# Layer norm rounded out of PSUM, a whole silu in the last two tiles, and work of three engines put earlier in a one-core decoder layer

## The chip, the cores and the metric

The kernel runs on one core of one Trainium2 chip. The metric is device time in microseconds (us), median of several runs. A core has five engines that work side by side and are tied together by semaphores: TensorE (PE in the profile), VectorE (DVE), ScalarE (ACT), GpSimd (POOL) and SyncE (SP), which here only issues transfers. Each takes its instructions in the order in which they are written, so an instruction that waits holds back everything behind it on its engine.

## The reference

For 8 sequences of 100 positions and width 512 the layer computes three blocks, each added to its input:

```
h = layernorm(x); g, v, d = h @ Wg.T + bg, h @ Wv.T + bv, h @ Wd.T + bd
a = 0.001 + 0.998 * sigmoid(d); s[t] = a[t] * s[t-1] + sigmoid(g[t]) * tanh(v[t]); x = x + s
q = layernorm(x) @ Wq.T; k, v = ctx @ Wk.T, ctx @ Wv.T          # ctx: (8, 722, 512)
x = x + softmax(where(mask, -inf, q @ k.T / sqrt(512))) @ v      # mask (100, 722), same for all
h = act_quant(layernorm(x))      # per row: round(h * 127/max|h|), back to scale
W' = weight_quant(W)             # sign-like weights -1, 0, 1 times mean|W|
x = x + act_quant(silu(h @ Wgate'.T) * (h @ Wup'.T)) @ Wdown'.T  # inner width 2048
```

## The kernel before, in words

Everything stays on the chip. A product that must be exact to fp32 is split: a tensor is rounded to a high part (name ending in `_hi`, written by ACT), the rest (`_lo`, by DVE or POOL) is taken by a subtraction, and PE runs three products for one (lines 630 to 632).

**Scan block.** `sru_*` go over 8 steps j: two halves of the positions times four blocks of 128 columns. For each step PE multiplies, ACT takes tanh of the three results (`sru_tanh(j)`, tiles tg, tv, td), DVE runs the scan (`sru_scan(j)`, scanT) and PE turns it back. Between those steps ACT takes absolute values of chunk c of feed-forward weight m (`weight_abs(m, c)`, line 1113, with their row sums; m = 0 w_gate, 1 w_up, 2 w_down). The table `ABS_AT` says behind which step j each stands. PE adds the sums over the partitions (L717), and `weight_scale(m)` on DVE makes the scale of the whole weight out of them.

**Attention.** The context of a batch b is read twice, as columns (`ctxT_raw`, for scores; two halves) and as rows (`ctx_raw`, for the value product `pv`). `cols_hi`/`cols_lo` and `ctx_rows_hi`/`rows_lo` split them on ACT and POOL. `q_lo(b)` on DVE splits the scaled queries (qs_lo, L1526), `y_lo` the attention's result, `scale_y` and `y_hi` on ACT come ahead of it, `xv` on PE multiplies it by the value weight. Batches 0 to 2 have whole fp32 scores.

**Feed-forward.** The 800 rows go through in seven tiles f: tile 3 (`SMALL`) has 32 rows, the others 128. For each tile DVE adds the attention (`ln3_sum`, x2), normalises (`ln3_mean`, `ln3_norm`), rounds to q3i (`ln3_round`, L1614), PE turns it (`turn_q3`, L862) and multiplies by gate and up in four columns of 512 (`gate_up(f, c)`, L885). ACT takes tanh of the gate (`tanh_gate`, L1206), DVE makes hid from it, and rounds hid to hqi (L1733 whole, L1739 a half; ACT the other half in the last two tiles). PE turns hqi (L933) and multiplies by w_down (L945; L959 in the last tile). `both(b, f)` on each engine pairs batch b with tile f = b - 2, for b = 3 to 6; the last batch and tiles 5 and 6 form the tail. There `last_gate` on DVE makes (tanh + 1) * gate, ACT copies the up product to SBUF (`copy_up`, tile ups), and POOL multiplies the two for the columns of `BY_POOL` (L620).

The engines' orders are written out by hand; there is no planner. The functions touched, and those that call them:

## Time and profile before

| | |
|---|---|
| median of 3 runs | 289.37 us (289.06 to 289.46) |
| the profiled execution | 290.31 us, of which its span 288.4 |
| PE busy | 271.7 us, 94% of the span |
| DVE, ACT, POOL busy | 216.0, 151.7 and 108.1 us |
| transfers | 46.58 MB |
| granted TensorE clock | 1.000 of full speed (2.4 GHz), the mean of the span |

The profile shows one execution, 0.94 us over the median. Its times count from the start of the span. The rows further down have a start, a duration, the engine, the line of the kernel, the operation, the tiles written and read, and in brackets the idle time of that engine just ahead with what ended it.

### The profile page before, as it was taken

To read this page: it belongs to the slowest core of one execution; us is meant where nothing else is said; L and a number is where in the kernel's file an instruction comes from. 1 tells how busy PE (TensorE), PEld (TensorE's weight loads), DVE (VectorE), ACT (ScalarE), POOL (GpSimd) and SP (SyncE) were. 2 spreads that over 40 slices of the span, in tenths; PEclk is the share of its full clock that TensorE was granted. 3 is DMA by queue.
4 is the path that set the end of the run, shared out by engine and by line. 5 is a ranking of instruction groups with operands and counts; after the bars stand their busy time and mean duration, and the time that the engine had idled before them with its cause. 6 is when DMAs were issued, how large, how long until landed. Compare 5 with 4: busy or idle time off the path is not lost.

```text
span 288.4 us, 4133 instructions
## 1 busy us (share of the span) xinstructions
PE 271.7 (94%) x1475; PEld 198.0 (69%) x1486; DVE 216.0 (75%) x470; ACT 151.7 (53%) x238; POOL 108.1 (38%) x77
## 2 busy tenths in 40 slices
PE   6999998999999998999898999999999699999985
PEld 6689997999997783536456558647757447654444
DVE  2777798988975893705799796888795888646992
ACT  1666299921784332327365744753736733715661
POOL 1107550003002000009905782594293890824530
PEclk9999999999999999999999999999999999999999
DMA  6999990088079973338453135342637210000002
GB/s 244 390 378 417 321 410 33 1 265 319 0 234 328 331 254 99 136 114 280 122 203 104 15 127 193 117 141 79 225 108 252 56 48 0 0 4 35 1 0 76
DMA packets 23411, 46.58 MB, mean 162 GB/s; under 512 B 1354, under 2 KB 9802, under 8 KB 22366
## 3 DMA queue, kind: packets, MB, share of 16 engines
q1 hardware_dynamic: 23390, 46.31, 47.6%
q8 instruction: 12, 0.20, 0.3%
q14 instruction: 9, 0.07, 0.1%
HBM read 44.66 MB, written 1.64 MB: 161 GB/s over the span
## 4 chain that ended last, share of the span: by engine, by line
PE 34%; DVE 11%; POOL 9%; DMA 4%; ACT 3%; issue 3%; ACTq 0%; DVEq 0%
PE bank L885 9%; POOL ctx_lo L581 5%; DMA wx_raw<-in_WxvT 4%; POOL ctxT_lo L572 4%; PE bank L630 4%; PE bank L632 3%; PE bank L631 3%; PE bank L945 2%; PE bank L829 2%; PE psS L795 2%; PE psS L630 2%; PE psS L631 1%; PE psS L632 1%; PE bank L959 1%; PE bank L933 1%
## 5 line engine op out<-in xcount | busy, mean ns | idle before, releaser
L572 POOL TENSOR_TENSOR ctxT_lo<-ctxT_raw,ctxT_hi 128x1448 fp32r<-128x1448 f32 (+1 forms) x10 | 33.3, 3335 | 54.6 <-ACT ctxT_hi L1151 54.6
L581 POOL TENSOR_TENSOR ctx_lo<-ctx_raw,ctx_hi 128x1536 fp32r<-128x1536 f32 (+2 forms) x17 | 41.3, 2452 | 12.5 <-ACT ctx_hi L1158 12.5
L1206 ACT ACTIVATE tt<-bank,col 128x512 f32<-128x512 f32 x23 | 15.8, 688 | 20.9 <-PE bank L885 17.7
L885 PE MATMUL bank<-w_up,h3T 128*128 128x512 bf16 x86 | 22.6, 379 | 0.1
L630 PE MATMUL bank<-hT_hi,w_lo 128*128 128x384 f32 (+1 forms) x64 | 22.5, 352 | 0.0
L885 PE MATMUL bank<-w_gate,h3T 128*128 128x512 bf16 x84 | 22.1, 379 | 0.3
L632 PE MATMUL bank<-hT_hi,w_hi 128*128 128x384 f32 (+1 forms) x64 | 22.0, 343 | 0.0
L631 PE MATMUL bank<-hT_lo,w_hi 128*128 128x384 f32 (+1 forms) x64 | 21.9, 342 | 0.0
L557 POOL TENSOR_SCALAR veps<-mv 128x3 f32<-128x3 f32 (+1 forms) x4 | 2.1, 521 | 51.4 <-DVE mv L1355 51.4
L1190 ACT ACTIVATE ys<-bank,col 100x512 f32<-100x512 f32 x8 | 5.5, 686 | 26.5 <-PE bank L632 21.4
L565 POOL TENSOR_TENSOR w_lo<-w_raw,w_hi 128x512 fp32r<-128x512 f32 x9 | 12.4, 1405 | 17.2 <-ACT w_hi L1091 17.2
L945 PE MATMUL bank<-w_down,hidT 128*128 128x512 bf16 x75 | 17.5, 379 | 1.1 <-ACT hidT L1233 0.9
L1158 ACT ACTIVATE ctx_hi<-ctx_raw 128x1536 fp32r<-128x1536 f32 (+2 forms) x18 | 18.0, 1061 | 0.0
L630 PE MATMUL bank<-ctx_hi,PT_lo 128*100 128x512 f32 (+1 forms) x36 | 15.2, 422 | 1.5 <-POOL ctx_lo L581 1.5
L1151 ACT ACTIVATE ctxT_hi<-ctxT_raw 128x1448 fp32r<-128x1448 f32 (+1 forms) x10 | 14.1, 1410 | 4.1 <-DMA ctxT_raw<-in_ctx_cols 4.1
L885 PEld LDWEIGHTS bank<-w_gate,h3T 128*128 128x128 bf16 x88 | 8.2, 98 | 10.8 <-DVE hid L1641 1.0
L885 PEld LDWEIGHTS bank<-w_up,h3T 128*128 128x128 bf16 x88 | 8.6, 98 | 10.1
L630 PE MATMUL psS<-ctxT_hi,qs_lo 128*100 128x362 f32 (+1 forms) x40 | 14.5, 363 | 0.8 <-POOL ctxT_lo L572 0.8
L1540 DVE TENSOR_TENSOR yT_lo<-bank,yT_hi 128x400 fp32r<-128x400 f32 (+6 forms) x14 | 5.9, 420 | 11.9 <-ACT yT_hi L1197 11.9
L631 PE MATMUL bank<-ctx_lo,PT_hi 128*100 128x512 f32 (+1 forms) x36 | 14.2, 394 | 0.0
L632 PE MATMUL bank<-ctx_hi,PT_hi 128*100 128x512 f32 (+1 forms) x36 | 14.2, 393 | 0.0
L945 PEld LDWEIGHTS bank<-w_down,hidT 128*128 128x128 bf16 x80 | 7.4, 98 | 8.8 <-issue 1.2
...
## 6 DMA issues: line engine op xcount, KB each, us to landing
...
raw<-in_w_gateT SPq DMA_DIRECT2D x1, 4096.0 KB, 20.5
raw<-in_w_downT SPq DMA_DIRECT2D x1, 4096.0 KB, 14.7
...
```

The costliest lines, as they stand in the source:

```text
L565: pool.tensor_tensor(w_lo[:, i, :, cols_of(e)], w_raw[:, i, :, cols_of(e)], as_f32(w_hi[:, i, :, cols_of(e)]), ALU.subtract).then_inc(w_re ...
L572: pool.tensor_tensor(ctxT_lo[:, :, t0:t1], ctxT_raw[:, :, t0:t1], as_f32(ctxT_hi[:, :, t0:t1]), ALU.subtract).then_inc(ctxT_ready[hf], 1)
L581: pool.tensor_tensor(ctx_lo[par][0:r, j0:j1, :], ctx_raw[par][0:r, j0:j1, :], as_f32(ctx_hi[0:r, j0:j1, :]), ALU.subtract).then_inc(ctx_re ...
L630: pe.matmul(dst, w_lo, x_hi, start=start, stop=False)
L631: pe.matmul(dst, w_hi, x_lo, start=False, stop=False)
L632: return pe.matmul(dst, w_hi, x_hi, start=False, stop=stop)
L885: mm = pe.matmul(gu_bank(f, c)[i][0:n, :], h3T[f % 2][:, k, 0:n], w[:, k, c * 512:(c + 1) * 512], start=(k == 0), stop=(k == KD - 1))
L945: mm = pe.matmul(to[0:n, :], hidT[:, i, 0:n], w_down[:, i, :], start=(i == 0), stop=(i == KI - 1))
L1151: act.activation(ctxT_hi[:, :, t0:t1], ctxT_raw[:, :, t0:t1], ACT.Copy).then_inc(ctxT_hi_ready[hf], 1)
L1158: act.activation(ctx_hi[0:r, j0:j1, :], ctx_raw[b % 2][0:r, j0:j1, :], ACT.Copy).then_inc(ctx_hi_ready, 1)
L1206: act.activation(tt[c % 2][:, :], gu_bank(f, c)[0], ACT.Tanh, scale=sg[par]).then_inc(t_ready, NC if f == SMALL else 1)
L1540: dve.tensor_tensor(in_groups(yT_lo[t % 2], t, cols), for_groups(psT[:, 0:KD * S].rearrange("p (k s) -> p k s", k=KD)[:, :, here], t), as_ ...
```

## The change

**Weights.** One `weight_abs` of w_gate moves to step 0. `weight_sum`, the first instruction of `weight_scale` until now, is a function of its own; for m = 0 it stands ahead of scan 2.

**Third batch.** On ACT `scale_y(0)` stands ahead of the rounding of the value weight (wx_hi), `cols_hi(3, 0)` ahead of `scale_y(1)`, and `ctx_rows_hi(2, (1, 2))` ahead of `p_hi(2)`; POOL takes two parts of the rows ahead of `ln3_rstd(0)`. DVE's `q_lo(4)` moves behind `y_lo(2, 1)`.

**Layer norm.** `ln3_sum` writes x2 to PSUM and takes the row's maximum in the same instruction. Mean, minimum and the rounding read it there; the largest magnitude comes from maximum, minimum and mean, so the rounding needs no reciprocal root (`rstd`), which is waited for only at `fac`. A new ACT instruction, `copy_x2`, brings x2 to SBUF; gate and up of the tile wait for it, as its bank is used again.

**Small tile.** In `both(5, 3)` ACT's `cols_hi(7, 0)` comes right behind the tanh instead of behind `copy_hid_small`; in `both(6, 4)` PE finishes the scores before `turn_q3`.

**Tail.** ACT writes silu of the gate itself (`silu_gate`); DVE's `last_gate` is gone. POOL has six products instead of seven, DVE multiplies columns 2 and 3 of the last tile, and hqi of tile 5 is rounded whole by DVE. PE turns tile 5 ahead of the last `gate_up(6, 3)`, and splits `down(5)` around the turning of tile 6.

The diff, cut to its core:

```diff
-    ABS_AT = {1: [(0, 0), (0, 1)], 2: [(0, 3), (1, 0), (1, 1)], 3: [(1, 2), (1, 3)]}
+    ABS_AT = {0: [(0, 0)], 1: [(0, 1), (0, 3)], 2: [(1, 0), (1, 1)], 3: [(1, 2), (1, 3)]}
...
-        LN3 = 9
...
+        LN3 = 10
...
-        BY_POOL = [(NT - 2, 0), (NT - 2, 1), (NT - 2, 2), (NT - 2, 3), (NT - 1, 0), (NT - 1, 1), (NT - 1, 2)]
+        BY_POOL = [(NT - 2, 0), (NT - 2, 1), (NT - 2, 2), (NT - 2, 3), (NT - 1, 0), (NT - 1, 1)]
...
-        def h3_bank(f):
...
-            return bank[0] if f == NT - 1 else bank[2]
+        def x2_bank(f):
...
+            return bank[0] if f == NT - 1 else bank[4] if f == 0 else bank[2]
...
-            rows_lo(2, 0, (0,))
+            rows_lo(2, 0, (0, 1))
             ln3_rstd(0)
-            rows_lo(2, 0, (1, 2))
+            rows_lo(2, 0, (2,))
...
                     pe.wait_ge(h3T_ready, f + 1)
+                    pe.wait_ge(x2_copied, f + 1)
...
-                pe.wait_ge(*((hqi_ready_a, f - NT + 3) if half == 1 and f >= NT - 2 else (hqi_ready, f + 1)))
+                pe.wait_ge(*((hqi_ready_a, 1) if half == 1 and f == NT - 1 else (hqi_ready, f + 1)))
...
-                scores(b + 1, 0, 0, KD - 1)
-                turn_q3(f, True)
-                scores(b + 1, 0, KD - 1, KD)
                 if f - 1 == SMALL:
+                    scores(b + 1, 0)
+                    turn_q3(f, True)
                     sum_groups(bank[3])
+                else:
+                    scores(b + 1, 0, 0, KD - 1)
+                    turn_q3(f, True)
+                    scores(b + 1, 0, KD - 1, KD)
...
-            for c in range(NC):
+            for c in range(NC - 1):
                 gate_up(last, c)
             turn_hid(f, 0, psY)
             turn_hid(f, 1, psT)
+            gate_up(last, NC - 1)
             pe.wait_ge(up_copied, 6)
-            down(f, bank[4])
+            down(f, bank[4], 0, KI - 2)
             turn_hid(last, 0, bank[3])
+            down(f, bank[4], KI - 2, KI)
             turn_hid(last, 1, psT)
-            pe.wait_ge(up_copied, 7)
+            pe.wait_ge(hid_ready, NC * f + 1)
...
+            def silu_gate(f, c, par):
...
+                act.wait_ge(gate_mm, NC * f + c + 1)
+                act.activation((hid_last if f == NT - 1 else hid)[0:n, c * 512:(c + 1) * 512], gu_bank(f, c)[0][0:n, :], ACT.Silu,
+                               scale=sg[par][0:n, :]).then_inc(pg_ready, 1)
...
+            def copy_x2(f):
...
+                act.wait_ge(q3_ready, f + 1)
+                if f >= SMALL:
+                    act.wait_ge(res_ready, (2, 1, 4, 5)[f - SMALL])
+                act.activation(x2_of(f)[:, :], x2_bank(f), ACT.Copy).then_inc(x2_copied, 1)
...
                     q_hi(b + 2)
+                copy_x2(f)
                 cols_hi(b + 1, 1)
                 for c in range(1 if f == SMALL else NC):
                     tanh_gate(f, c, f % 2)
                 if f == SMALL:
+                    cols_hi(b + 2, 0)
                     scale_y(b)
                     round_small()
                     y_hi(b)
                     copy_hid_small(bank[3])
-                    cols_hi(b + 2, 0)
                     softmax(b + 1)
                     return
...
+            scale_y(0, first=True)
             act.wait_ge(xv_in, 16)
             act.activation(wx_hi[:, :, :], wx_raw[:, :, :], ACT.Copy).then_inc(wx_hi_ready, 1)
-            scale_y(0, first=True)
...
             q_hi(3)
+            cols_hi(3, 0)
             scale_y(1)
-            cols_hi(3, 0)
             y_hi(1)
             ctx_rows_hi(2, (0,))
             softmax(2)
+            ctx_rows_hi(2, (1, 2))
             p_hi(2)
-            ctx_rows_hi(2, (1, 2))
             q_hi(4)
+            copy_x2(0)
             cols_hi(3, 1)
             scale_y(2)
...
             copy_hid(f - 1, 1, psT)
+            copy_x2(f)
             scale_y(b)
             y_hi(b)
+            act.activation(spare[:, :], eps[:, :], ACT.Silu).then_inc(passed_a, 1)
             for c in range(NC):
-                tanh_gate(f, c, f % 2)
+                if c == NC - 1:
+                    copy_x2(last)
+                silu_gate(f, c, f % 2)
                 copy_up(c)
-            for c in range(NC - 1):
-                tanh_gate(last, c, last % 2)
+            for c in range(NC - 2):
+                silu_gate(last, c, last % 2)
                 copy_up(NC + c)
-            round_second(f, hid)
-            tanh_gate(last, NC - 1, last % 2)
+            silu_gate(last, NC - 2, last % 2)
             copy_hid(f, 0, psY)
+            silu_gate(last, NC - 1, last % 2)
...
-            def weight_scale(m):
+            def weight_sum(m):
                 dve.wait_ge(wall_ready, m + 1)
                 dve.tensor_reduce(wtot[:, m:m + 1], wall[m], AX.X, ALU.add).then_inc(wstep, 1)
+            def weight_scale(m):
                 dve.wait_ge(wstep, 3 * m + 1)
...
                 if j == 4:
+                    weight_sum(1)
                     weight_scale(1)
+                if j == 2:
+                    weight_sum(0)
                 sru_scan(j)
...
-                dve.tensor_tensor(x2_of(f)[0:n, :], psY[0:n, :], x1[0:n, f, :], ALU.add).then_inc(x2_ready, 1)
+                dve.sem_inc(passed, 1)
+                dve.tensor_tensor_reduce(out=x2_bank(f)[0:n, :], in0=psY[0:n, :], in1=x1[0:n, f, :], scale=1.0, scalar=-3e38,
+                                         op0=ALU.add, op1=ALU.max, accum_out=top[0:n, :]).then_inc(x2_ready, 1)
...
-                dve.bn_stats(stats[0:n, 0, :], x2_of(f)[0:n, :]).then_inc(ln3_step, 1)
+                dve.bn_stats(stats[0:n, 0, :], x2_bank(f)[0:n, :]).then_inc(ln3_step, 1)
...
-                ln3_norm(f, par)
+                ln3_reach(f, par)
...
+            def ln3_reach(f, par):
...
-                dve.tensor_scalar(h3[0:n, :], x2_of(f)[0:n, :], mv[0:n, 0, 0:1], rstd[0:n, 0:1],
-                                  ALU.subtract, ALU.mult).then_inc(ln3_step, 1)
+                dve.tensor_reduce(low[0:n, :], x2_bank(f)[0:n, :], AX.X, ALU.min).then_inc(ln3_step, 1)
+                dve.wait_ge(mv3_ready, f + 1)
+                dve.tensor_scalar(above[0:n, :], top[0:n, :], mv[0:n, 0, 0:1], CLIP_EPS * LN_EPS ** 0.5,
+                                  ALU.subtract, ALU.max).then_inc(ln3_step, 1)
+                dve.wait_ge(ln3_step, n0 + 2)
+                dve.tensor_scalar(below[0:n, :], low[0:n, :], mv[0:n, 0, 0:1], -1.0, ALU.subtract, ALU.mult).then_inc(ln3_step, 1)
+                dve.wait_ge(ln3_step, n0 + 4)
+                dve.tensor_scalar(am[0:n, :], above[0:n, :], below[0:n, :], None, ALU.max).then_inc(ln3_step, 1)
...
-                dve.tensor_reduce(am[0:n, :], h3[0:n, :], AX.X, ALU.max, apply_absolute_value=True).then_inc(ln3_step, 1)
...
-                dve.tensor_scalar(q3i[0:n, :], h3[0:n, :], s127[0:n, :], None, ALU.mult).then_inc(q3_ready, 1)
-                dve.tensor_scalar(fac[0:n, :], am[0:n, :], 1.0 / 127.0, None, ALU.mult).then_inc(ln3_step, 1)
-                dve.wait_ge(ln3_step, n0 + 7)
+                dve.tensor_scalar(q3i[0:n, :], x2_bank(f)[0:n, :], mv[0:n, 0, 0:1], s127[0:n, :], ALU.subtract, ALU.mult).then_inc(q3_ready, 1)
+                dve.wait_ge(rstd3_ready, f + 1)
+                dve.tensor_scalar(fac[0:n, :], am[0:n, :], rstd[0:n, 0:1], 1.0 / 127.0, ALU.mult, ALU.mult).then_inc(ln3_step, 1)
...
+                if f >= NT - 2:
+                    dve.tensor_scalar(sg[par][0:n, :], fac[0:n, :], winv[0:n, 0:1], None, ALU.mult).then_inc(sg_ready, 1)
+                    dve.tensor_scalar(cf[par][0:n, :], fac[0:n, :], winv[0:n, 1:2], None, ALU.mult).then_inc(ln3_step, 2)
+                    return
...
+            def last_product(c):
...
+                hc = hid_last[0:n, c * 512:(c + 1) * 512]
+                dve.wait_ge(pg_ready, NC * f + c + 1)
+                dve.wait_ge(up_mm, NC * f + c + 1)
+                dve.tensor_tensor(hc, hc, gu_bank(f, c)[1][0:n, :], ALU.mult).then_inc(hid_ready, 1)
...
-                if last:
-                    dve.wait_ge(hqi_ready_a, 1)
...
+                dve.wait_ge(x2_copied, f + 1)
...
-            q_lo(4)
             hidden(0, 0)
             y_lo(2, 0)
             hidden(0, 1)
             y_lo(2, 1)
+            q_lo(4)
...
-            last_gate(f, 0)
-            ln3_norm(last, last % 2)
-            last_gate(f, 1)
-            ln3_round(last, last % 2)
+            ln3_quant(last, last % 2)
             copy_q3(last)
-            last_gate(f, 2)
-            last_max(0)
-            last_gate(f, 3)
-            last_max(1)
-            last_gate(last, 0)
-            last_max(2)
-            last_max(3)
-            hidden_scale(f, f % 2)
-            round_first(f, hid)
-            down_scale(f, f % 2)
-            last_gate(last, 1)
-            last_gate(last, 2)
+            for i in range(NC):
+                last_max(i)
+            quant_hidden(f, f % 2)
             last_max(4)
-            last_gate(last, 3)
+            last_product(NC - 2)
             last_max(5)
-            c, n = NC - 1, ROWS[last]
-            hc = hid_last[0:n, c * 512:(c + 1) * 512]
-            dve.wait_ge(pg_ready, NC * last + c + 1)
-            dve.wait_ge(up_mm, NC * last + c + 1)
-            dve.tensor_tensor(hc, hc, gu_bank(last, c)[1][0:n, :], ALU.mult).then_inc(hid_ready, 1)
-            last_max(6)
-            dve.wait_ge(hid_ready, NC * f + 1)
-            dve.tensor_reduce(hm4_last[0:n, c:c + 1], hc, AX.X, ALU.max, apply_absolute_value=True).then_inc(max_last_ready, 1)
+            last_product_max(NC - 2)
+            last_product(NC - 1)
+            last_product_max(NC - 1)
+            n = ROWS[last]
```

ACT in the scan block, before: w_hi are the scan weights' high parts of block 2, then steps 1 and 2.

```order
L1091 ACTIVATE w_hi<-w_raw 128x4x128 x3
L1102 ACTIVATE tg<-bank,bias 128x384
L1102 ACTIVATE tv<-bank,bias 128x384
L1102 ACTIVATE td<-bank,bias 128x384
L1076 ACTIVATE hT_hi_61<-bank 128x4x32
L1076 ACTIVATE hT_hi_61<-bank 128x4x128
L1091 ACTIVATE w_hi<-w_raw 128x4x128 x3
L1113 ACTIVATE w_gate,wsum<-raw_49 128x2048 x2
```

The same place in the changed kernel:

```order
L1103 ACTIVATE w_hi<-w_raw 128x4x128 x3
L1125 ACTIVATE w_gate,wsum<-raw_49 128x2048
L1114 ACTIVATE tg<-bank,bias 128x384
L1114 ACTIVATE tv<-bank,bias 128x384
L1114 ACTIVATE td<-bank,bias 128x384
L1088 ACTIVATE hT_hi_61<-bank 128x4x32
L1088 ACTIVATE hT_hi_61<-bank 128x4x128
L1103 ACTIVATE w_hi<-w_raw 128x4x128 x3
L1125 ACTIVATE w_gate,wsum<-raw_49 128x2048 x2
```

One absolute-value instruction, which reads the whole transfer of w_gate (raw), now stands ahead of the tanh of step 1.

ACT around the small tile, before: ctxT_hi 128x4x362 is `cols_hi(7, 0)`, ys and yT_hi belong to batch 5, hqi, hidT to tile 3.

```order
L1206 ACTIVATE tt_105<-bank,col 128x512
L1190 ACTIVATE ys<-bank,col 100x512
L1241 ACTIVATE hqi<-hid,col 128x512
L1197 ACTIVATE yT_hi_95<-bank 128x4x44
L1197 ACTIVATE yT_hi_96<-bank 128x4x56
L1245 ACTIVATE hidT<-bank 128x512
L1151 ACTIVATE ctxT_hi<-ctxT_raw 128x4x362
```

The same place in the changed kernel:

```order
L1237 ACTIVATE x_101<-bank 128x512
L1163 ACTIVATE ctxT_hi<-ctxT_raw 128x4x360
L1218 ACTIVATE tt_105<-bank,col 128x512
L1163 ACTIVATE ctxT_hi<-ctxT_raw 128x4x362
L1202 ACTIVATE ys<-bank,col 100x512
L1272 ACTIVATE hqi<-hid,col 128x512
L1209 ACTIVATE yT_hi_95<-bank 128x4x44
```

The columns' high part went ahead of five instructions, and x_101, the copy of x2, is new.

DVE in the tail, before: hid and hqi belong to tile 5, hid_last to tile 6; col holds maxima and scales.

```order
L1691 SCALAR_TENSOR_TENSOR hid_last<-tt_105,psS 128x512
L1702 TENSOR_REDUCE col<-hid 128x1 x2
L1712 TENSOR_REDUCE col<-col 128x1
L1715 TENSOR_SCALAR col<-col 128x1
L1717 RECIPROCAL col<-col 128x1
L1724 TENSOR_SCALAR col<-col 128x1
L1739 TENSOR_SCALAR hqi<-hid,col 128x1024
L1743 TENSOR_SCALAR col<-col,winv 128x1
L1691 SCALAR_TENSOR_TENSOR hid_last<-tt_106,bank 128x512
L1691 SCALAR_TENSOR_TENSOR hid_last<-tt_105,bank 128x512
```

The same place in the changed kernel:

```order
L1741 TENSOR_REDUCE col<-hid 128x1 x4
L1765 TENSOR_REDUCE col<-col 128x1
L1768 TENSOR_SCALAR col<-col 128x1
L1770 RECIPROCAL col<-col 128x1
L1774 TENSOR_SCALAR col<-col 128x1
L1783 TENSOR_SCALAR hqi<-hid,col 128x2048
L1793 TENSOR_SCALAR col<-col,winv 128x1
L1738 TENSOR_REDUCE col<-hid_last 128x1
L1750 TENSOR_TENSOR hid_last<-hid_last,bank 128x512
```

The gate products are gone from DVE, and the rounding of tile 5 covers 2048 elements of a row instead of 1024.

## Rows read from the trace of the kernel before

**Rows 1.** Waits of PE over the whole span: in total, times, longest (us).

```profile
PE bank L862 <- DVE q3i L1614: 2.3, 2, 1.8
...
PE bank L842 <- ACT ys L1190: 1.9, 3, 1.4
...
PE bank L717 <- ACT w_gate L1113: 1.3, 1, 1.3
```

**Rows 2.** Waits of PE from 125 to 145 us.

```profile
PE bank L630 <- POOL ctx_lo L581: 1.3, 2, 0.7
PE bank L630 <- DVE yT_lo L1540: 0.3, 1, 0.3
```

**Rows 3.** SP, its timeline from 10 to 20 us: start, duration.

```profile
13.83 0.64 SPq L470 DMA_DIRECT2D raw<-in_w_gateT  x1
```

**Rows 4.** DMA issues of the page: size, us from issue to landing.

```profile
raw<-in_w_gateT SPq DMA_DIRECT2D x1, 4096.0 KB, 20.5
```

**Rows 5.** ACT, timeline from 25 to 47 us.

```profile
34.28 0.58 ACT L1102 ACTIVATE tg<-bank,bias 128x384 f32<-128x384 f32 x1 [5.85 <-DVE scanT L1404]
...
37.90 1.93 ACT L1113 ACTIVATE w_gate<-raw 128x2048 bf16<-128x2048 f32 x1
```

**Rows 6.** DVE, timeline from 33 to 74 us.

```profile
46.78 0.17 DVE L1432 TENSOR_REDUCE wtot<-bank 128x1 f32<-128x4 f32 x1 [0.38 <-PE bank L717]
...
59.30 0.16 DVE L1432 TENSOR_REDUCE wtot<-bank 128x1 f32<-128x4 f32 x1 [0.84 <-PE bank L717]
...
70.89 0.25 DVE L1411 TENSOR_SCALAR scanT<-scanT 128x96 f32<-128x96 f32 x1
```

**Rows 7.** DVE, timeline from 114 to 120 us.

```profile
115.27 2.29 DVE L1816 TENSOR_TENSOR wx_lo<-wx_raw,wx_hi 128x2048 fp32r<-128x2048 f32 x1 [4.89 <-ACT wx_hi L1304]
...
118.21 0.54 DVE L1552 CUSTOM_DVE_ANT_0 sm<-psS,maskbias 100x362 f32<-100x362 f32 x1
```

**Rows 8.** PE, timeline from 114 to 120 us.

```profile
118.90 1.43 PE L795 MATMUL psS<-ctxT_raw,qT 128*100 128x362 f32 x4
```

**Rows 9.** POOL, timeline from 120 to 150 us.

```profile
130.45 3.31 POOL L572 TENSOR_TENSOR ctxT_lo<-ctxT_raw,ctxT_hi 128x1448 fp32r<-128x1448 f32 x1 [40.62 <-ACT ctxT_hi L1151]
...
141.56 3.25 POOL L572 TENSOR_TENSOR ctxT_lo<-ctxT_raw,ctxT_hi 128x1440 fp32r<-128x1440 f32 x1
```

**Rows 10.** DVE, timeline from 120 to 160 us.

```profile
143.09 2.15 DVE L1526 TENSOR_TENSOR qs_lo<-qT,qs_hi 128x400 fp32r<-128x400 f32 x1
```

**Rows 11.** A group of the page: count, busy, mean ns, idle before it.

```profile
L1206 ACT ACTIVATE tt<-bank,col 128x512 f32<-128x512 f32 x23 | 15.8, 688 | 20.9 <-PE bank L885 17.7
```

**Rows 12.** The tile ctxT_raw from 205 to 216 us: its issue, and landing.

```profile
L483 SPq DMA_DIRECT2D ctxT_raw<-in_ctx_cols x1: 368/368/368, 210.6 to 210.6; - x1
...
DMA to landing us min/median/max: 4.3/4.3/4.3
```

**Rows 13.** POOL, timeline from 203 to 232 us.

```profile
207.66 5.85 POOL L581 TENSOR_TENSOR ctx_lo<-ctx_raw,ctx_hi 128x1536 fp32r<-128x1536 f32 x2 [1.02 <-ACT ctx_hi L1158]
...
222.16 3.29 POOL L572 TENSOR_TENSOR ctxT_lo<-ctxT_raw,ctxT_hi 128x1448 fp32r<-128x1448 f32 x1 [4.95 <-ACT ctxT_hi L1151]
```

**Rows 14.** DVE, timeline from 205 to 236 us.

```profile
211.32 2.73 DVE L1776 TENSOR_TENSOR ctx_lo<-ctx_raw,ctx_hi 82x512 fp32r<-82x512 f32 x1
...
218.40 0.55 DVE L1526 TENSOR_TENSOR qs_lo<-qT,qs_hi 128x400 fp32r<-128x400 f32 x1
```

**Rows 15.** PE, timeline from 214 to 232 us.

```profile
220.00 0.50 PE L630 MATMUL bank<-wx_hi,yT_lo 128*128 128x512 f32 x1
```

**Rows 16.** The tile hqi: ns min/median/max, first and last start.

```profile
L1733 DVE TENSOR_SCALAR hqi<-hid,col x4: 1286/1632/1983, 154.8 to 241.6; 128x2048 int16<-128x2048 f32 x4
```

**Rows 17.** POOL, timeline from 256 to 289 us.

```profile
268.85 2.51 POOL L620 TENSOR_TENSOR hid<-hid,ups 128x512 f32<-128x512 f32 x2 [2.33 <-ACT ups L1216]
```

**Rows 18.** DVE, timeline from 258 to 289 us.

```profile
273.26 0.75 DVE L1739 TENSOR_SCALAR hqi<-hid,col 128x1024 int16<-128x1024 f32 x1
...
279.86 0.75 DVE L1739 TENSOR_SCALAR hqi<-hid_last,col 128x1024 int16<-128x1024 f32 x1
```

More of the change, by code:

```diff
@@ L94, in decoder_layer @@
         am, ra, s127, fac, cf0, hm, ha, hr, hsc = (col[:, i:i + 1] for i in range(5, 14))
+        top, low, above, below = (col[:, i:i + 1] for i in range(28, 32))
         sg, cf, fo = ([col[:, i:i + 1], col[:, i + 1:i + 2]] for i in (14, 16, 18))
@@ L1227, in copy_hid @@
                 n = ROWS[f]
-                if half == 0 and f > 0:
+                if half == 0 and 0 < f < NT - 1:
                     act.wait_ge(down_mm, f)
```

43 lines of the change are left out of this document (22 added, 21 removed).

## The prediction

> **What bounds the kernel now.** I read the waits of PE first. PE is busy nearly throughout, so only what fills one of its few gaps, or makes a new one, moves the end. The reader is to see which gaps there are [rows 1]: 2.3 us for q3i (one of 1.8), 1.9 for ys in three, 1.3 for w_gate; and around 130 us 1.3 for ctx_lo and 0.3 for yT_lo [rows 2]. The change aims at most of them, 7.1 us in sum. So the second reading, the timelines of ACT, DVE and POOL around each gap, asks what is late next once it is filled. In the tail the last thing PE waits for is DVE's second rounding, which starts at 279.86 and takes 0.75 [rows 18].
>
> All terms are made against the profiled execution, 290.31 us (span 288.4 and 1.91 around it), 0.94 over the median of the runs. Minus is time gained.
>
> **The weights, +0.6.** The gap of 1.3 for w_gate [rows 1] goes, since the sums are ready earlier. But the moved instruction needs the transfer of w_gate: issued at 13.83 [rows 3], landing 20.5 later [rows 4], so at 34.33. ACT gets to it early: it has been idle for 5.85 when step 1's tanh starts at 34.28 [rows 5], hence since 28.43. It now stands and waits until 34.33, works 1.93 [rows 5], and the tanh that could start at 34.28 starts at about 36.25. Behind it on ACT are the tanh of step 1, two row parts, the next scan weights and the other absolute values; DVE waits for these tanh, PE for the scan. So a delay of 34.33 + 1.93 - 34.28, about 1.97, enters the chain. What takes it up again lies on DVE: the wait and the sum at 46.78 leave the place between scan 2 and the scale (0.38 + 0.17 = 0.55), and the wait of 0.84 at 59.30 for PE [rows 6] shrinks by as much as DVE comes later. 1.97 - 0.55 - 0.84 = 0.58. The last scan that PE turns in this block ends on DVE at 70.89 + 0.25 = 71.14 [rows 6], with no idle time of DVE left to take more. Bounds: nothing of the delay passes and DVE's own relief counts (-0.2, estimated as under half of 0.55), or all of it passes (+1.97). I take +0.6, the sum of the rows.
>
> **ys ahead of the value weight, -0.1.** The gap of 1.4 [rows 1] goes. ACT's rounding of the weight is then later, and DVE's wx_lo behind it too (115.27, 2.29 long), and in DVE's order the score maximum at 118.21, 0.54 long, stands behind wx_lo [rows 7]. It ends at 118.75, and PE takes the next batch's scores into that bank at 118.90 [rows 8]: 0.15 of slack is all that can be had. Bounds: 0.7 worse (ACT's ys delays wx_hi by one instruction of 0.69 [rows 11]) to 0.15 better; I take -0.1, the nearer.
>
> **Third batch, -1.0.** POOL had stood idle for 40.62 when the columns' high part came, and started at 130.45 [rows 9], so whatever ACT gains POOL gains. The waits of PE for ctx_lo (1.3) and yT_lo (0.3) [rows 2] go: 1.6 sooner at the first gate product. q_lo(4) at 143.09 took 2.15 [rows 10]; the same operation took 0.55 elsewhere [rows 14]. It ran against POOL's 141.56 + 3.25 = 144.81 [rows 9] and is 0.43 longer than that overlap of 1.72. Moved behind the second product it costs 0.55 there, so of the 1.6 some 1.0 is left at the third product, from which DVE's maxima, the softmax of batch 3 and the rounding of hid follow. Bounds: 0 (another transfer is late) and -1.6.
>
> **Layer norm, tiles 1 to 3, nothing.** DVE reads the row more often but no longer waits for rstd, and loses one pass over it. The new copy_x2 is one ACT operation of about 0.69 by the nearest row, and ACT idles 20.9 in front of its 23 tanh [rows 11], for gate products that PE has not made; PE meanwhile finishes a quarter of the scores. With that cover gone, each tile would lose up to 0.69.
>
> **Small tile, nothing, out of two large halves.** Of the wait of 1.8 for tile 4's q3i [rows 1] I take 1.2 as gained: the rounding is no longer behind rstd, PE finishes the scores first, and their columns are ready earlier. The rest is DVE's own chain. Against it: the columns of batch 7 are issued at 210.6 and land 4.3 later [rows 12], at 214.9. ACT now splits them at once; POOL, which has been working since 207.66 and then idles 4.95 ahead of 222.16 [rows 13], starts at about 217.25 and ends at 220.55 (3.29 long [rows 13]). In that time falls DVE's q_lo(7) at 218.40, 0.55 long [rows 14]. What such a pair does is seen at 211.32: DVE's ctx_lo, a subtraction of like size, took 2.73 and ended (214.05) just after POOL's operation (207.66 + 5.85 = 213.51) [rows 13, 14]. So q_lo(7) ends near 221.0, the split of y behind it 0.35 later, and xv(4), which PE had started at 220.00 [rows 15], starts at about 221.4: +1.4. With the gain of 1.2, about 0. Bounds: -1.2 and +1.4.
> By the Trainium skill, page "SBUF — State Buffer", section "Who interferes with whom", a VectorE instruction with two SBUF inputs and a GpSimd one that reads SBUF exclude each other for the whole instruction, and the one that started first decides. The row of 2.73 agrees: the end follows POOL's end. If the two shared the port instead at half speed each, q_lo(7) would take 1.1, its end come 0.55 late, and the term would be about -0.7 rather than 0.
>
> **Tail, +0.2.** ACT's silu removes tanh, DVE's products and their hand-over ahead of POOL, which idled 2.33 ahead of its third product at 268.85 [rows 17]. The fourth product and its maximum come about 1.4 sooner, so the rounding of tile 5 starts near 271.85 instead of 273.26 [rows 18]. It is now 2048 wide: 1.29 alone, up to 1.98 in the rows where POOL works beside it [rows 16]. Here POOL's last two products, 1.26 each (2.51 for two [rows 17]), fall into it: between 1.29 and 1.29 + 1.26 = 2.55, I take 2.5. It ends at 273.15 or 274.35, PE waits for it with the last gate product still to come, and through that product, its maximum and the scale the second rounding starts at 279.0 to 279.9, against 279.86 [rows 18]. PE's rest is the same work, in another order. The spare activation that calls silu first, ahead of the tail's gates, lies in ACT's idle time there, as the tanh did [rows 11]; it costs nothing, or 0.69 if ACT were late. Bounds -0.5 and +0.3, taken near the upper end since the pair of engines does meet.
>
> **Sum.** +0.6 - 0.1 - 1.0 + 0 + 0.2 = -0.3: 290.0 as profiled, 289.07 from the median of 289.37. I call 0.2% (0.58 us) what a measurement can tell, so no change is 288.79 to 289.95, and the forecast is no change: 289.1.
>
> **Rivals.**
> - *The engines do not meet.* POOL's split and q_lo(7) miss each other by a few tenths (ACT a little later, or DVE a little earlier), and the rounding in the tail runs alone. For it: q_lo takes 0.55 whenever POOL is idle [rows 14], and an earlier start of all by 1.0 shifts the two engines unlike. Against: POOL's 3.29 is a wide target. Time: the small tile gives -1.2, the tail -0.5 instead of +0.2: 289.07 - 1.2 - 0.7 = 287.2.
> - *ACT's wait for the weights costs nothing*, because PE is ahead of DVE by enough work in the scan block or the transfer lands sooner. For it: PE's gap of 1.3 is given back there. Against: DVE had no idle time left at 70.89 [rows 6]. Time: -0.2 in place of +0.6, 288.3.
> - *Slower: ACT's wait passes through whole.* Place: ACT at step 1; mechanism: the queue of ACT holds tanh, row parts and scan weights behind a transfer that lands at 34.33. The two cushions on DVE fail if ACT's later absolute values are late as well, so that the sum at 59.30 still waits its 0.84. Price 1.97 instead of 0.6: 290.4. It decides, with all else as forecast, from a cost of 1.5.
>
> **How the numbers follow.** Forecast 0.42 (own range 288.5 to 289.9: most of it no change, 0.31, with 0.09 faster and 0.02 slower). No meeting 0.25, all faster. Weights free 0.11 (0.07 faster, 0.04 no change). Wait passes through 0.22 (0.19 slower, 0.03 no change). Together faster 0.41, no change 0.38, slower 0.21. The range takes in the first rival at its low end and the last at its high end: 287.0 to 290.6.
>
> **What would show it.** Weights: in ACT's timeline an idle stretch that ends at 34.3 with the transfer as releaser, tanh of step 1 at about 36.25, the last scan about 0.6 late, no wait of PE for w_gate. Third batch: no waits for ctx_lo before the first gate product, q_lo(4) at about 0.55, the first rounding of hid 1.0 sooner against the scan's end. Small tile: q_lo(7) above 2 us ending with POOL's split, and a wait of PE for yT_lo ahead of xv(4). Tail: rounding of tile 5 at 1.3 or 2.5, no wait of PE for ACT's silu beyond it. The prediction is wrong if tanh of step 1 does not move, if q_lo(7) takes 0.55, or if PE waits in every tile for copy_x2.

## The result, and the profile after

The changed kernel takes 286.71 us (median of 4 runs, 286.62 to 286.76), the kernel before 289.41 beside it: ratio 0.991, 95% interval 0.9896 to 0.9924. The forecast was 289.1 with a range of 287.0 to 290.6. The kernel is faster by 2.7 us, which the forecast called no change, and lies 0.3 under the range. Two later sets, on two chips, gave 286.82 (ratio 0.9907, 0.9894 to 0.992) and 286.66 (0.9902, 0.9882 to 0.9922).

The waits of PE after, as in [rows 1] (in total, times, longest), without the first, a wait of 2.2 at the start of the span that stands in both kernels:

```profile
PE psS L634 <- issue: 1.1, 1, 1.1
PE psS L799 <- DVE col L1595: 1.0, 1, 1.0
PE psS L634 <- POOL ctxT_lo L576: 0.9, 1, 0.9
PE bank L699 <- DVE x L1462: 0.7, 1, 0.7
```

The waits for q3i, ctx_lo and w_gate are gone, and in their place stand one of 1.0 for DVE's score maximum (col) and one of 1.1 ahead of the scores in the pair of batch 6 and tile 4. The wait for ys, 1.9 before, is left with 0.5; but a second profile of the kernel before (first experiment) has no more than that either:

```profile
PE bank L842 <- ACT ys L1190: 0.5, 2, 0.3
```

Where the time went is read best by cutting each span at instructions that every kernel here has: the first tanh of the scan block, scan 5 on DVE, PE's turning of the probabilities of batch 1 and of batch 3, PE's sums of the small tile (`sum_groups`, just ahead of tile 4's gate), the first gate product of tile 6, DVE's second rounding in the tail, the end. The profile of the kernel before that was shown is not a typical one, so the second one stands beside it. Lengths of the stages in us:

| stage | before, shown | before, second | after | after less second | predicted |
|---|---|---|---|---|---|
| to the first tanh | 23.73 | 23.86 | 24.15 | +0.29 | 0 |
| scan block to scan 5 (weights) | 46.10 | 46.08 | 46.04 | -0.04 | +0.6 |
| to the turning of batch 1 (ys, value weight) | 51.56 | 50.11 | 50.85 | +0.74 | -0.1 |
| to the turning of batch 3 (third batch, q_lo) | 33.70 | 33.71 | 32.44 | -1.27 | -1.0 |
| to the sums of the small tile (tiles 1 to 3) | 74.90 | 74.84 | 73.68 | -1.16 | 0 |
| to the first gate of tile 6 | 38.24 | 38.25 | 38.51 | +0.26 | 0 |
| tail to the second rounding | 11.63 | 11.62 | 10.41 | -1.21 | +0.2 with the next |
| to the end of the span | 8.54 | 8.53 | 8.72 | +0.19 | |
| span | 288.40 | 287.00 | 284.80 | -2.20 | -0.3 |

The stages add up to 2.20, the medians differ by 2.7: the second profile belongs to a run of 288.89, 0.5 under the median of 289.41.

Scan block: ACT and DVE of the kernel after, against [rows 5, 6].

```profile
34.28 1.91 ACT L1125 ACTIVATE w_gate<-raw 128x2048 bf16<-128x2048 f32 x1 [5.66 <-DMA raw<-in_w_gateT]
...
36.19 0.56 ACT L1114 ACTIVATE tg<-bank,bias 128x384 f32<-128x384 f32 x1
```

```profile
46.14 0.16 DVE L1470 TENSOR_REDUCE wtot<-bank 128x1 f32<-128x4 f32 x1 [0.22 <-PE bank L721]
...
59.67 0.15 DVE L1470 TENSOR_REDUCE wtot<-bank 128x1 f32<-128x4 f32 x1
...
70.19 1.02 DVE L1442 TENSOR_TENSOR_SCAN scanT<-td,tg 128x416 f32<-128x416 f32 x1
```

The wait for the transfer and the tanh at 36.2 came as predicted, and the two cushions, the places on DVE where the prediction saw the delay taken up again, did so: against the second profile, from the first tanh on, scan 2 is 1.59 late, scan 3 0.90 and scan 4 not at all, and the second sum waits no longer.

Small tile: POOL and DVE of the kernel after, against [rows 13, 14], with one more row of the kernel before (first).

```profile
211.11 2.40 POOL L581 TENSOR_TENSOR ctx_lo<-ctx_raw,ctx_hi 128x1024 fp32r<-128x1024 f32 x1
```

```profile
206.11 3.53 POOL L585 TENSOR_TENSOR ctx_lo<-ctx_raw,ctx_hi 128x1536 fp32r<-128x1536 f32 x1 [0.79 <-ACT ctx_hi L1170]
209.58 2.88 POOL L585 TENSOR_TENSOR ctx_lo<-ctx_raw,ctx_hi 128x1024 fp32r<-128x1024 f32 x1
212.41 3.28 POOL L576 TENSOR_TENSOR ctxT_lo<-ctxT_raw,ctxT_hi 128x1440 fp32r<-128x1440 f32 x1
215.64 3.65 POOL L576 TENSOR_TENSOR ctxT_lo<-ctxT_raw,ctxT_hi 128x1448 fp32r<-128x1448 f32 x1
```

```profile
209.29 0.89 DVE L1827 TENSOR_TENSOR ctx_lo<-ctx_raw,ctx_hi 82x512 fp32r<-82x512 f32 x1
...
215.22 0.91 DVE L1569 TENSOR_TENSOR qs_lo<-qT,qs_hi 128x400 fp32r<-128x400 f32 x1
```

POOL does its operations back to back, in pairs; the moment between the two of a pair is called the seam here. Before, POOL's second operation on ctx_lo started at 211.11, DVE's ctx_lo came 0.21 behind that seam, 3.66 behind the pair's start (211.32 - 207.66), and stood until the operation ended (2.73 [rows 14]). Now it comes 0.29 ahead of the seam, 3.18 behind the pair's start (209.29 - 206.11), goes in there and takes 0.89, and POOL's second operation takes 2.88 for 2.40. q_lo(7) starts at 215.22, not at 218.4, again ahead of a seam (215.64), and takes 0.91; POOL's operation behind it takes 3.65 for the 3.29 of [rows 13].

Tail: DVE and POOL of the kernel after, against [rows 17, 18].

```profile
269.27 1.43 DVE L1783 TENSOR_SCALAR hqi<-hid,col 128x2048 int16<-128x2048 f32 x1
...
276.08 0.75 DVE L1789 TENSOR_SCALAR hqi<-hid_last,col 128x1024 int16<-128x1024 f32 x1
```

```profile
268.35 1.27 POOL L624 TENSOR_TENSOR hid_last<-hid_last,ups 128x512 f32<-128x512 f32 x1 [0.72 <-ACT ups L1247]
270.08 1.75 POOL L624 TENSOR_TENSOR hid_last<-hid_last,ups 128x512 f32<-128x512 f32 x1 [0.46 <-ACT ups L1247]
```

The whole rounding takes 1.43, not 2.5. POOL's product that starts inside it is the one that is held (1.75 for 1.27). DVE pays little for the product that POOL is still at: 0.35 of it is left, and the rounding takes 0.14 more than the 1.29 that it takes alone. It is so in the kernel before, where one of the roundings of 1.98 [rows 16] starts with 0.89 of POOL's operation left and takes 0.69 more (DVE, then POOL):

```profile
174.16 1.98 DVE L1733 TENSOR_SCALAR hqi<-hid,col 128x2048 int16<-128x2048 f32 x1
```

```profile
171.75 3.30 POOL L572 TENSOR_TENSOR ctxT_lo<-ctxT_raw,ctxT_hi 128x1448 fp32r<-128x1448 f32 x1 [1.21 <-ACT ctxT_hi L1151]
```

### The profile page after: what moved, and what is told of

Same layout as the page of the kernel before. It is cut to its first block, busy times and chain, and to the rows that moved or that the text cites. A ratio compares the mean times of both kernels' runs of the same rounds, so it can differ in the third digit from the quotient of the medians.

```text
span 284.8 us, 4154 instructions
## 1 busy us (share of the span) xinstructions
PE 271.3 (95%) x1474; PEld 197.7 (69%) x1486; DVE 206.7 (73%) x475; ACT 155.3 (55%) x245; POOL 107.9 (38%) x76
## 4 chain that ended last, share of the span: by engine, by line
PE 56%; DVE 18%; DMA 7%; POOL 5%; SPq 4%; ACT 4%; issue 4%; DVEq 0%
PE bank L890 12%; PE bank L634 8%; DMA raw<-in_w_gateT 7%; PE bank L636 7%; PE bank L635 7%; PE bank L833 4%; POOL ctx_lo L585 3%; PE bank L951 3%; PE psS L799 2%; PE psS L634 2%; PE psS L635 2%; PE psS L636 2%; DVE w_gate L1483 2%; DVE scanT L1442 1%; PE bank L939 1%
## 5 line engine op out<-in xcount | busy, mean ns | idle before, releaser
L1218 ACT ACTIVATE tt<-bank,col 128x512 f32<-128x512 f32 x17 | 11.6, 685 | 12.8 <-PE bank L890 11.7
L1683 DVE SCALAR_TENSOR_TENSOR hid<-tt,bank 128x512 f32<-128x512 f32 x16 | 10.9, 683 | 4.2 <-ACT tt L1218 4.0
```

The source lines that it names most:

```text
L1218: act.activation(tt[c % 2][:, :], gu_bank(f, c)[0], ACT.Tanh, scale=sg[par]).then_inc(t_ready, NC if f == SMALL else 1)
```

## The experiments

The first is the kernel before and one is the changed kernel, both without an edit; all others are edits of the changed kernel, with the name in brackets by which the last part refers to them. A stage's length below is from the same cuts.

**The kernel before, once more.** No edit. 

> The kernel before, unchanged, profiled a second time. Theory: the first profile of it stands 0.94 us above its median because the transfer of the value weight (wx_raw) landed late, at 113.33 instead of the 112.4 at which it lands in the changed kernel's profile, and the whole of PE waits for it there. Then this profile has wx_hi start at about 112.4, time about 289.4 and the same distances elsewhere. Rival: the excess lies elsewhere (spread over the span); then wx_hi starts at 113.3 again, also at about 289.4.

It took 288.89. ACT, then DVE, of this second profile:

```profile
111.98 1.91 ACT L1304 ACTIVATE wx_hi<-wx_raw 128x2048 fp32r<-128x2048 f32 x1 [4.42 <-DMA wx_raw<-in_WxvT]
```

```profile
113.93 2.29 DVE L1816 TENSOR_TENSOR wx_lo<-wx_raw,wx_hi 128x2048 fp32r<-128x2048 f32 x1 [3.40 <-ACT wx_hi L1304]
```

The low part, 115.27 in [rows 7], starts 1.34 sooner, because the transfer landed at 111.98; the other stages agree within 0.13. (The run of this profile is itself 0.25 under the 289.14 of the nine others beside it.) The excess of the first profile was this landing.

**Weights as before (x_noweights).**

```diff
-    ABS_AT = {0: [(0, 0)], 1: [(0, 1), (0, 3)], 2: [(1, 0), (1, 1)], 3: [(1, 2), (1, 3)]}
+    ABS_AT = {1: [(0, 0), (0, 1)], 2: [(0, 3), (1, 0), (1, 1)], 3: [(1, 2), (1, 3)]}
...
-                if j == 2:
-
-                    weight_sum(0)
                 sru_scan(j)
...
                 if j == 2:
+                    weight_sum(0)
                     weight_scale(0)
```

> The changed kernel with the weight sums as before (first absolute value behind step 1, the total behind scan 2). By the prediction's term (+0.6) it is 0.4 to 0.6 us faster than the changed kernel's 286.71: 286.1 to 286.3. Rival: the delay of the scan block is swallowed where PE waits for the value weight's low part at 118 us; then 286.6 to 286.8, with the last scan 0.3 us earlier and the scores of batch 2 no earlier.

286.72, ratio 0.9912 (0.9897 to 0.9928): not to be told from the changed kernel. The scan stage is 46.08, against 46.04 after, so in this pair of profiles the term is 0 and nothing has to be swallowed later; the rival's reason was wrong, its number right.

**ys behind the value weight again (x_noys).**

```diff
-            scale_y(0, first=True)
             act.wait_ge(xv_in, 16)
             act.activation(wx_hi[:, :, :], wx_raw[:, :, :], ACT.Copy).then_inc(wx_hi_ready, 1)
+            scale_y(0, first=True)
```

> The changed kernel with scale_y(0) behind the rounding of the value weight again. By the prediction's term (-0.1) 286.8. Rival 1: the two profiles' 0.70 is B's gain, so 287.4. Rival 2: with the transfer landing at 112.4 the rounding of the weight would start at once and ys only follow, so DVE's low part of the weight comes 0.5 us sooner and the kernel is faster, 286.2.

286.19, ratio 0.9895 (0.9882 to 0.9909): rival 2. ACT of the changed kernel, then of this one:

```profile
112.40 0.69 ACT L1202 ACTIVATE ys<-bank,col 100x512 f32<-100x512 f32 x1 [4.63 <-PE bank L833]
112.98 1.90 ACT L1337 ACTIVATE wx_hi<-wx_raw 128x2048 fp32r<-128x2048 f32 x1
```

```profile
112.63 1.91 ACT L1336 ACTIVATE wx_hi<-wx_raw 128x2048 fp32r<-128x2048 f32 x1 [4.77 <-DMA wx_raw<-in_WxvT]
114.45 0.67 ACT L1202 ACTIVATE ys<-bank,col 100x512 f32<-100x512 f32 x1
```

The stage is 50.42 against 50.85: by 0.43 this part of the change is a loss, since wx_lo and the score maximum behind it on DVE are what PE waits for (1.0 for L1595 above; that wait is gone here).

**Rounding of tile 5 split again (x_split).** DVE rounds 1024 columns, ACT the others behind its silu of column 2; the wait of the last scale for ACT's half is back.

```diff
             silu_gate(last, NC - 2, last % 2)
+            round_second(f, hid)
...
-            quant_hidden(f, f % 2)
+            hidden_scale(f, f % 2)
+            round_first(f, hid)
+            down_scale(f, f % 2)
```

> The changed kernel with the rounding of tile 5 split again between DVE and ACT (1024 columns each). By the prediction (the whole rounding on DVE costs up to 1.8 us against 0.75) it is faster by up to 0.4: 286.3. Rival: DVE took the port first and needed only 1.43, while ACT's half would stand behind its silu and end about 0.6 us later than DVE's whole: 286.9 to 287.3.

287.29, ratio 0.9932 (0.9919 to 0.9944): the rival. ACT, then PE, of this kernel:

```profile
270.81 1.14 ACT L1254 ACTIVATE hqi<-hid,col 128x1024 int16<-128x1024 f32 x1
```

```profile
272.00 0.62 PE L939 MATMUL bank<-ident_b,hqi 128*128 128x128 bf16 x8 [0.51 <-ACT hqi L1254]
```

ACT's half starts 1.56 after the scale is there (269.25); the tail stage is 11.10 against 10.41. DVE's half ends just behind the start of POOL's second product, and that product takes its 1.27 again:

```profile
269.29 0.90 DVE L1793 TENSOR_SCALAR hqi<-hid,col 128x1024 int16<-128x1024 f32 x1
```

```profile
270.10 1.27 POOL L624 TENSOR_TENSOR hid_last<-hid_last,ups 128x512 f32<-128x512 f32 x1 [0.46 <-ACT ups L1247]
```

**The changed kernel again (after_again, after_third).** No edit; twice, with the sets that follow. 

> The changed kernel, unchanged, on the chip of the three that follow, so that they can be set against it. 286.6 to 286.8 if before is 289.1 to 289.4. It also tells whether the weights' old order (286.72 on the other chip) differs at all: at a ratio to before of 0.9907 the old order was 0.25 slower, at 0.9916 it was the same.

286.82 (286.12 to 287.51). In its profiled run, 287.51, ACT reads:

```profile
35.06 1.91 ACT L1125 ACTIVATE w_gate<-raw 128x2048 bf16<-128x2048 f32 x1 [6.34 <-DMA raw<-in_w_gateT]
```

The transfer lands 0.78 later than in the other run, and the scan stage is 46.82, by as much longer: beyond the cushions it passes through whole. Set against the kernel before, this set (0.9907) and the weights' old order (0.9912) have intervals that overlap, so the medians cannot tell the two orders apart. 

> The changed kernel on the chip of these two, to set them against it: 286.1 to 287.5 as before, with the runs late where the transfer of w_gate lands late.

 That set gave 286.66 (286.21 to 286.9).

**q_lo(4) ahead of the products again (x_noqlo).** The move of q_lo(4) is undone. 

> The changed kernel with q_lo(4) ahead of hidden(0,0) again. By the prediction's theory of the two engines it starts at 141.1, when POOL's split of the columns (3.25) has just begun, takes over 3 us, and the first product of tile 0 starts at about 144.5 instead of 142.7: turn_p(3) about 1.0 to 1.5 late, 287.6 to 288.1. Rival: DVE gets in first, q_lo takes 0.6 in DVE's idle time of 1.51 there: 286.2, since 0.5 goes from between the second and the third product.

286.35, ratio 0.991 (0.9894 to 0.9925): no slower by the median, and its five other runs took 286.12 to 286.91; but its profiled run took 287.70. POOL and DVE of that run:

```profile
140.90 3.24 POOL L576 TENSOR_TENSOR ctxT_lo<-ctxT_raw,ctxT_hi 128x1440 fp32r<-128x1440 f32 x1 [1.69 <-ACT ctxT_hi L1163]
```

```profile
140.92 3.66 DVE L1569 TENSOR_TENSOR qs_lo<-qT,qs_hi 128x400 fp32r<-128x400 f32 x1
```

POOL was 0.02 ahead, DVE stood until it ended, and the stage was 33.52 against 32.44. That DVE gets in first in the unprofiled runs would explain their times, but no profile of one shows it: what the move of q_lo(4) is worth stays open.

**Third batch's columns and rows in the old order (x_nothird).** ACT's cols_hi(3,0), ctx_rows_hi(2) and POOL's rows_lo(2) go back. 

> The changed kernel with the third batch's columns and rows in the old order on ACT and POOL (cols_hi(3,0), ctx_rows_hi(2), rows_lo(2)), q_lo(4) left where it is. By the prediction, PE waits again 1.3 for ctx_lo and 0.3 for yT_lo, and loses most of it: 287.7 to 288.2. Rival: DVE's chain of products sets turn_p(3) anyway, so that only 0.5 or less comes back: 286.8 to 287.2.

288.36, ratio 0.9971 (0.996 to 0.9982): 1.5 lost, a little more than was expected; the stage is 34.10, and PE waits again 1.3 for ctx_lo.

**Columns of batch 7 late again (x_nocols).** ACT's cols_hi(7,0) goes back behind copy_hid_small. 

> The changed kernel with cols_hi(7,0) behind copy_hid_small again. POOL then splits these columns at about 220.8 to 224.1, and PE, which waits for DVE's PT_lo until 224.65 now, hardly notices: 286.6 to 286.9. Rival 1 (the small tile's gain is this move): 287.1 to 287.5. Rival 2 (the move costs through the meeting of the two engines, as predicted): faster, 285.7 or less.

286.51, ratio 0.9908 (0.9895 to 0.9921): no difference. The move that the prediction weighed most in this stage neither gains nor costs.

**q_lo(7) made late (x_lateqlo).**

```diff
                     quant_small(f, f % 2)
+                    for i in range(2):
+                        dve.tensor_reduce(held[:, i:i + 1], hid[:, 0:512], AX.X, ALU.max)
                     q_lo(b + 2)
```

> The changed kernel with two extra row maxima (results unused) on DVE ahead of q_lo(7), so that it comes 1.3 us later, about 216.5, when POOL's second split (from about 216.0) has started. Theory of the meeting (the prediction's step for the small tile, which the changed kernel escaped because its q_lo came at 215.2): q_lo(7) is held until POOL ends at about 219.3, the split of y comes 1.9 late, xv(4) starts at about 220.4 instead of 218.4, and 1 to 2 us are lost: 287.8 to 288.8. Rival: the two do not exclude each other, q_lo takes 0.55 to 0.9 and ends before the split of y at 218.0: 286.7 to 286.9.

287.84, ratio 0.9956 (0.9943 to 0.997): about 1.1 lost. POOL and DVE:

```profile
212.50 6.56 POOL L577 TENSOR_TENSOR ctxT_lo<-ctxT_raw,ctxT_hi 128x1440 fp32r<-128x1440 f32 x2
```

```profile
216.60 2.88 DVE L1570 TENSOR_TENSOR qs_lo<-qT,qs_hi 128x400 fp32r<-128x400 f32 x1
```

With 1.26 us of work ahead of it q_lo falls behind the start of POOL's second operation and ends (219.48) after POOL's end (219.06); PE waits 1.1 for yT_lo. The predicted meeting exists; the changed kernel passes it by.

**The tail of before (x_oldtail).** Tanh, last_gate, seven products on POOL, the split rounding and PE's order of before, on the new layer norm. 

> The changed kernel with the tail of before (tanh and DVE's gate products, seven products on POOL, tile 5's rounding split, turning after the last gate), its layer norm still out of PSUM. By the milestones of the two profiles the new tail is worth 1.2: 287.8 to 288.1. By the prediction's term (+0.2, the new tail a loss) it would be 286.5.

287.41, ratio 0.9944 (0.9931 to 0.9956): the new tail is worth 0.6 to 0.75 by the medians, less than expected. From the first gate of tile 6 to the second rounding this kernel takes 11.63, the kernel before 11.62, the changed one 10.41; 0.2 to 0.3 comes back in the last stage. By these stages the tail is worth 0.9 to 1.0; in the profiled runs 0.3 of that is offset ahead of the tail, whose first gate of tile 6 comes at 265.36 here and at 265.67 in the changed kernel.

**q3i behind rstd again (x_rstd).**

```diff
                 dve.wait_ge(ln3_step, n0 + 7)
+                dve.wait_ge(rstd3_ready, f + 1)
                 if f > 0:
                     dve.wait_ge(q3_turned, f)
```

> The changed kernel with the wait for rstd ahead of the rounding q3i again, all else as changed. Theory: what the small tile's stage gained (about 0.9 to 1.2 between xv(4) and the last tile) is that q3i of tile 4 no longer waits for POOL; then rstd at 224.64 would hold q3i back little (q3i starts at 226.06 in the changed kernel, after rstd is done), and nothing changes: 286.7. The gain would then be the passes over the row that DVE saves and PE's order. Rival: POOL's rstd is late where its queue is full, and 0.4 to 0.8 is lost: 287.1 to 287.5.

286.22, ratio 0.9899 (0.9885 to 0.9912): no loss. That the rounding no longer names rstd is not by itself the gain. In tile 0 DVE does wait for it, and the third batch's stage is 32.43 all the same:

```profile
138.08 0.81 DVE L1657 TENSOR_SCALAR q3i<-bank,mv,col 128x512 int16<-128x512 f32 x1 [0.43 <-POOL rstd L593]
```

The stage to the sums of the small tile is even shorter here, 73.24 against 73.68. DVE's mean of tile 4 is two instructions, and between them DVE stands still for 0.50 in the changed kernel and for 0.14 here (first the changed kernel, then this one):

```profile
222.37 0.70 DVE L1623 BATCH_NORM_STATS2 stats<-bank 128x6 f32<-128x512 f32 x1
223.57 0.18 DVE L1626 BATCH_NORM_AGGREGATE mv<-stats 128x2 f32<-128x6 f32 x1 [0.50 <-DVE stats L1623]
```

```profile
222.14 0.70 DVE L1623 BATCH_NORM_STATS2 stats<-bank 128x6 f32<-128x512 f32 x1
222.98 0.18 DVE L1626 BATCH_NORM_AGGREGATE mv<-stats 128x2 f32<-128x6 f32 x1
```

The pause is 0.49 or 0.50 in eleven profiles, and 0.14 to 0.16 in both of the kernel before and in x_rstd, x_lateqlo, x_oldln and x_best, whose edits add, drop or move DVE's instructions there or ahead; x_noweights and x_noqlo, which only move some far ahead of it, keep 0.49 and 0.50. Nothing here shows its cause.

**The layer norm of before (x_oldln).** x2 to SBUF, normalised, rounding from that, no copy_x2; every move and the tail kept. 

> The changed kernel with the layer norm of before (x2 to SBUF, normalised, largest magnitude of that, rounding behind rstd, no copy_x2), all its moves and its tail kept. Theory: the gain of about 1.2 between the turning of batch 3 and tile 4's sums is this, since PE waited 1.8 for tile 4's q3i in the kernel before and not at all in the changed one, and 0.4 at tile 3: 287.6 to 288.2, with PE waiting 0.8 or more for q3i of tile 4. Rival: PE's new order (scores whole, then the turning) did it, and 0.3 or less comes back: 286.8 to 287.1.

289.73, ratio 1.0014 (0.9999 to 1.0029): the whole gain is gone, 1.5 more than the worst that was expected. DVE and the waits of PE:

```profile
211.48 2.73 DVE L1811 TENSOR_TENSOR ctx_lo<-ctx_raw,ctx_hi 82x512 fp32r<-82x512 f32 x1
...
218.57 2.68 DVE L1554 TENSOR_TENSOR qs_lo<-qT,qs_hi 128x400 fp32r<-128x400 f32 x1
```

```profile
PE bank L866 <- DVE q3i L1642: 2.6, 3, 1.4
...
PE bank L634 <- DVE yT_lo L1568: 1.3, 1, 1.3
```

This is the prediction's small tile to the letter: q_lo at 218.57, 2.68 long, xv(4) held 1.3. And in the third batch's stage (33.91) the old rounding takes 1.47, more than the 1.27 gained there, since the normalising, with four more instructions between it and the rounding, stands behind POOL's rstd, which the moves had pushed behind two parts of the rows:

```profile
138.54 0.81 DVE L1623 TENSOR_SCALAR bank<-x,mv,rstd 128x512 f32<-128x512 f32 x1 [2.13 <-POOL rstd L593]
```

**PE's old order in tile 4 (x_peorder).** The last quarter of the scores goes back behind the turning of q3i. 

> The changed kernel with PE's old order in the pair of batch 6 and tile 4: the last quarter of the scores behind the turning of q3i. If the shorter layer norm made the gain, q3i is there in time either way and PE only swaps two pieces: 286.6 to 286.9. Rival, that order made it: 0.5 (the quarter of the scores) to 1.0 slower, 287.2 to 287.8.

287.29, ratio 0.9928 (0.9908 to 0.9948), against 286.66 on the same chip: 0.6 lost, the rival's lower end. PE waits 0.6 for q3i there and has the quarter still to do behind it. Of this stage's 1.16 somewhat under half (0.49: 74.17 against 73.68) hangs on PE's order, and all of it on the layer norm (75.22): the two are needed together.

**A faster version (x_best).** Weights and ys as before, and in tile 4 PT_lo ahead of the mean:

```diff
-                ln3_stats(f, f % 2)
-                p_lo(b)
+                if f - 1 == SMALL:
+                    ln3_sum(f, f % 2)
+                    p_lo(b)
+                    ln3_mean(f, f % 2)
+                else:
+                    ln3_stats(f, f % 2)
+                    p_lo(b)
```

> The changed kernel with the old order of the weight sums, ys behind the rounding of the value weight again, and in tile 4 DVE's PT_lo ahead of the mean, because PE waits 1.11 for it at 224.65. Of ys 0.5 is to be had (286.2), of PT_lo 0 to 0.4, of the weights nothing on the mean: 285.8 to 286.2. Rival: PT_lo ahead delays q3i by its 0.87, and PE waits there instead: 286.4 to 286.8.

285.70, ratio 0.9881 (0.9868 to 0.9895): faster than both kernels, 1.0 less than the changed one. The stage with ys gives 0.57 of it (50.28), the small tile's 0.30 (73.38). PE no longer waits 1.1 at the scores but 0.9 for q3i behind them, so q3i decides, and the 0.30 is not shown to be PT_lo's: DVE's pause ahead of q3i is the short one here, as in x_rstd, which leaves PT_lo where it was and has 73.24.

## Why the prediction was wrong

Forecast and table lie 1.90 apart (-0.3 and -2.20). Two steps make most of it, the small tile (1.16) and the tail (1.22 with the last stage); the others partly cancel.

- *Small tile, "nothing, out of two large halves"*: the step that failed first. The half gained was about right (1.2 predicted, 1.16 measured over the stage). The half lost did not take place, because the step left q_lo(7) at its old time, 218.40, while it let everything else come earlier. The layer norm's shorter way put DVE 0.48 further ahead of POOL in this tile (3.18 for 3.66 behind the pair's start; 3.66 again with the old layer norm), where 0.2 were enough for ctx_lo to slip in at POOL's seam; of the 1.8 saved there q_lo(7) kept 1.2 (5.93 behind ctx_lo's start instead of 7.08), and so came ahead of POOL's second operation. x_oldln and x_lateqlo show the other outcome at the predicted price: xv(4) held 1.3 and 1.1, against +1.4. In x_lateqlo the stage is 0.9 longer (74.56), although DVE's pause in tile 4 is 0.36 shorter there.
- *Tail, "+0.2"*: the start of the rounding was right (271.85 predicted; 269.27 measured, on a kernel that was 2.56 ahead of the first profile at the first gate of tile 6). The step "between 1.29 and 2.55, I take 2.5" failed: it took 1.43. It assumed that DVE waits for a whole POOL product. In fact the first product had 0.35 left, which cost DVE 0.14, and the second had to wait for DVE. The rows of 1.98 that the step quotes [rows 16] could have said so, since DVE paid there for the 0.89 that POOL had left and not for a whole operation. The term does not follow from its own times either: 279.0 to 279.9 against 279.86 gives -0.86 to +0.04, not -0.5 to +0.3. Measured is -1.21, with 0.19 given back in the last stage. x_split shows that the whole rounding is worth 0.69 of it; what of the new tail gives the rest was not separated. The activation that calls silu ahead of time, for which 0 or 0.69 was allowed, brought a table load of 1.28 (ACT_TABLE_LOAD at 254.76), in ACT's idle time.
- *Layer norm, "nothing"*: counted by PE's waits in tiles 1 to 3 alone. x_oldln shows that the gain of the third batch and of the small tile rest on it: the moves put POOL's rstd later, and a layer norm whose first pass over x2 waits for rstd cannot bear that; one that needs it no sooner than the rounding, its last pass, can (x_rstd). I had priced the parts one by one, each on the kernel before. The stage to the first gate of tile 6, 0.26 longer, is 38.32 in x_oldln, so about 0.2 of that is a cost of the new layer norm that the prediction did not have.
- *Weights, +0.6*: measured 0 in these profiles. The delay at the tanh came, and the cushions took all of it, 1.6 where the prediction counted 0.55 + 0.84. How much is left depends on when the transfer lands: in all thirteen profiles with the moved instruction the stage is 35.9 longer than the time from the first tanh to the landing. That time is 10.13 here and 9.92 to 10.93 over the thirteen, and so the stage is 45.83 to 46.82, 46.22 in the mean; with the old order it is 46.07 to 46.10 in four profiles. The prediction's landing, 10.60 behind the first tanh (34.33 - 23.73), would have cost 0.4. The sum was right as a mechanism; in the mean the move is a small loss, 0.14.
- *ys, -0.1*: the stage measured +0.74, the upper bound that I gave (0.7). Both the slack of 0.15 and the gap of 1.4 that the move was to fill were read from a profile in which the transfer was late; with its usual landing there is no such gap, and ACT's ys stands in the way of the rounding. x_noys gives 0.43 of the 0.74 back; the other 0.31 goes with the landing of the value weight, which counted from scan 5 comes 0.31 later in its profile (112.63) than in the second one of the kernel before (111.98).
- *Third batch, -1.0*: right, -1.27. It needs the row order (1.66 is lost without it) and the new layer norm (1.47); without q_lo's move 1.08 is lost in the one profile, in which POOL comes first.

The first rival, that the engines do not meet (287.2, chance 0.25), was nearest, and right that DVE is not held for long. Its reason holds in part: the engines do meet in both places, but at the end of a POOL operation, so that q_lo(7) takes 0.91 and the rounding 1.43. That its total against the first profile, -2.2, is also the table's is luck: its +0.6 for the weights, -0.1 for ys and -0.5 for the tail were each off by 0.5 or more, in both directions.

The Trainium skill, page "SBUF — State Buffer", section "Who interferes with whom", says that the one that issues first keeps the port for its whole instruction and the other blocks. The traces here bear it out from both sides: 3.66 for a q_lo that came 0.02 after POOL, 1.75 for a POOL product that came inside DVE's rounding. They differ in the amount for the rounding itself, which was held 0.14 where the first product had 0.35 left. I had used this rule only against DVE.
